# Last layer norm of a vision tower with routed experts: two halves of tiles, the reciprocal root as a GpSimd power, four stores

## What was changed

The last norm goes in two halves of eight tiles. Its reciprocal root is one `pow` of GpSimd per half, with a tile of -0.5 as exponent, in place of the steps on VectorE. ScalarE applies tiles 0 to 7 and 13 to 15, VectorE tiles 8 to 12. SyncE issues six of the eight loads and ScalarE's queue two. The output goes out in four stores of 256 KB. The constants of the waits on `zeros` rise by one for the new memset.

```diff
@@ -187,6 +187,7 @@
+        minus_half = sb("minus_half", [P, 8])
@@ -291,6 +292,8 @@
+        var_ok = sem("var_ok")
+        rstd_ok = sem("rstd_ok")
@@ -324,7 +327,7 @@
-                sp.wait_ge(zeros, 2)
+                sp.wait_ge(zeros, 3)
@@ -399,18 +402,22 @@
             with sp.Fori(EARLY_STEPS // U, rest) as j:
                 loads(j, place_row)
             loads(rest, place_row, range(2, U))
-            for a in range(2):
-                sp.wait_ge(added[a], rest * (8 * U) + (8 * U + 32))
-                for h in range(4):
-                    sp.dma_start(acc[:, a, 4 * h:4 * h + 4, :],
-                                 sums[a][0:TOKENS, :].rearrange("(p t) d -> p t d", t=TILES)[:, 4 * h:4 * h + 4, :]
-                                 ).then_inc(sums_in[h], 16)
-            H = TILES // 2
-            for h in range(2):
-                sp.wait_ge(fin_ok, h + 1)
-                sp.wait_ge(fin_act, h + 1)
-                sp.dma_start(out[:, h * H:(h + 1) * H, :], acc[:, 0, h * H:(h + 1) * H, :]).then_inc(out_done, 16)
-            sp.wait_ge(out_done, 32)
+            def load_sums(dma, a, quarters):
+                for h in quarters:
+                    dma.dma_start(acc[:, a, 4 * h:4 * h + 4, :],
+                                  sums[a][0:TOKENS, :].rearrange("(p t) d -> p t d", t=TILES)[:, 4 * h:4 * h + 4, :]
+                                  ).then_inc(sums_in[h], 16)
+
+            sp.wait_ge(added[0], rest * (8 * U) + (8 * U + 32))
+            load_sums(sp, 0, range(4))
+            sp.wait_ge(added[1], rest * (8 * U) + (8 * U + 32))
+            load_sums(sp, 1, (0, 1))
+            for h, ready in ((0, (fin_act, 1)), (1, (fin_act, 2)), (2, (fin_ok, 1)), (3, (fin_ok, 2))):
+                sp.wait_ge(*ready)
+                if h == 3:
+                    sp.wait_ge(fin_act, 3)
+                sp.dma_start(out[:, 4 * h:4 * h + 4, :], acc[:, 0, 4 * h:4 * h + 4, :]).then_inc(out_done, 16)
+            sp.wait_ge(out_done, 64)
 
         @block.gpsimd
         def _(pool):
@@ -434,6 +441,7 @@
                                          (steps16[:, :], [[P, TILES + 1]], 0, 0)):
                 pool.iota(dst, pattern=pat, base=start, channel_multiplier=mul,
                           allow_small_or_imprecise_dtypes=True).then_inc(ident_ok, 1)
+            pool.memset(minus_half[:, :], -0.5).then_inc(zeros, 1)
             pool.memset(kblk[:, :, :], 0.0).then_inc(zeros, 1)
             pool.memset(vblkT[:, :, :], 0.0).then_inc(zeros, 1)
             pool.memset(qT[:, QT:QT + IMG], 0.0).then_inc(zeros, 1)
@@ -498,6 +506,10 @@
                 pool.wait_ge(sums_in[h], 32)
                 pool.tensor_tensor(acc[:, 0, 4 * h:4 * h + 4, :], acc[:, 0, 4 * h:4 * h + 4, :],
                                    acc[:, 1, 4 * h:4 * h + 4, :], ALU.add).then_inc(summed[h - 2], 1)
+            for h in range(2):
+                pool.wait_ge(var_ok, h + 1)
+                pool.tensor_tensor(rstdb[:, 8 * h:8 * h + 8], veps[:, 8 * h:8 * h + 8], minus_half[:, :],
+                                   ALU.pow).then_inc(rstd_ok, 1)
 
         @block.scalar
         def _(ac):
@@ -656,9 +668,14 @@
             with ac.Fori(EARLY_STEPS // U, rest) as j:
                 hidden(j, expert_row)
             hidden(rest, expert_row, last=True)
-            ac.wait_ge(shift_ok, 1)
-            for h in range(2):
-                for t in range(h * 8 + LAST_DVE, h * 8 + 8):
+            ac.wait_ge(added[1], rest * (8 * U) + (8 * U + 32))
+            for h in (2, 3):
+                ac.dma_start(acc[:, 1, 4 * h:4 * h + 4, :],
+                             sums[1][0:TOKENS, :].rearrange("(p t) d -> p t d", t=TILES)[:, 4 * h:4 * h + 4, :]
+                             ).then_inc(sums_in[h], 16)
+            for n, tiles in enumerate((range(0, 4), range(4, 8), range(8 + LAST_DVE, 16))):
+                ac.wait_ge(shift_ok, 2 if n == 2 else 1)
+                for t in tiles:
                     last = ac.activation(acc[:, 0, t, :], acc[:, 0, t, :], ACT.Identity, bias=shift[:, t:t + 1],
                                          scale=rstdb[:, t:t + 1])
                 last.then_inc(fin_act, 1)
@@ -999,28 +1016,40 @@
                 results(j, expert_row)
             results(rest, expert_row, last=True)
 
-            H = TILES // 2
+            def moments(tiles):
+                for t in tiles:
+                    step(nc.vector.bn_stats(st6b[:, t, :], acc[:, 0, t, :]))
+
+            def variances(h):
+                settled()
+                for t in range(8 * h, 8 * h + 8):
+                    step(nc.vector.bn_aggr(mvb[:, t, :], st6b[:, t, :]))
+                settled()
+                nc.vector.tensor_scalar(veps[:, 8 * h:8 * h + 8], mvb[:, 8 * h:8 * h + 8, 1], LN_EPS, None, ALU.add
+                                        ).then_inc(var_ok, 1)
+
+            def shifts(h):
+                dve.wait_ge(rstd_ok, h + 1)
+                nc.vector.scalar_tensor_tensor(out=shift[:, 8 * h:8 * h + 8], in0=mvb[:, 8 * h:8 * h + 8, 0],
+                                               scalar=-1.0, in1=rstdb[:, 8 * h:8 * h + 8],
+                                               op0=ALU.mult, op1=ALU.mult).then_inc(shift_ok, 1)
+
             for h in range(2):
                 dve.wait_ge(sums_in[h], 32)
                 step(nc.vector.tensor_tensor(acc[:, 0, 4 * h:4 * h + 4, :], acc[:, 0, 4 * h:4 * h + 4, :],
                                              acc[:, 1, 4 * h:4 * h + 4, :], ALU.add))
-            for h in range(4):
-                if h < 2:
-                    settled()
-                else:
-                    dve.wait_ge(summed[h - 2], 1)
-                for t in range(4 * h, 4 * h + 4):
-                    step(nc.vector.bn_stats(st6b[:, t, :], acc[:, 0, t, :]))
             settled()
-            for t in range(TILES):
-                step(nc.vector.bn_aggr(mvb[:, t, :], st6b[:, t, :]))
-            settled()
-            rsqrt(rstdb[:, :], mvb[:, :, 1], LN_EPS, TILES)
-
-            nc.vector.scalar_tensor_tensor(out=shift[:, :], in0=mvb[:, :, 0], scalar=-1.0,
-                                           in1=rstdb[:, :], op0=ALU.mult, op1=ALU.mult).then_inc(shift_ok, 1)
-            for h in range(2):
-                for t in range(h * H, h * H + LAST_DVE):
+            moments(range(0, 8))
+            variances(0)
+            dve.wait_ge(summed[0], 1)
+            moments(range(8, 12))
+            shifts(0)
+            dve.wait_ge(summed[1], 1)
+            moments(range(12, 16))
+            variances(1)
+            shifts(1)
+            for tiles in (range(8, 12), range(12, 8 + LAST_DVE)):
+                for t in tiles:
                     last = nc.vector.tensor_scalar(acc[:, 0, t, :], acc[:, 0, t, :], mvb[:, t, 0:1],
                                                    rstdb[:, t:t + 1], ALU.subtract, ALU.mult)
                 last.then_inc(fin_ok, 1)
@@ -1108,7 +1137,7 @@
                 pe.wait_ge(kblk_in, 128 * (q + 1))
                 pe.wait_ge(q_ok, q + 1)
                 pe.wait_ge(v_ok, q + 1)
-                pe.wait_ge(zeros, 4)
+                pe.wait_ge(zeros, 5)
                 for i in range(IPQ):
                     j, c = i // 4, i % 4
                     last = T.matmul(SC[j // 4][32 * c:32 * c + 32, (j % 4) * P:(j % 4 + 1) * P],
```

## What the kernel has to compute

```python
h = tok(x, ...)                     # shifted patches, 16x16 convolution, norm, dense
h = _layernorm(h + attn(h, ...))    # 8 heads, 16 tokens per image
h = _layernorm(h + ffn(h, ...))     # 16 experts of 128 -> 512 -> 128, routed per token

def _layernorm(x, axis=-1, eps=1e-05):
    m = jnp.mean(x, axis=axis, keepdims=True)
    v = jnp.var(x, axis=axis, keepdims=True)
    return (x - m) / jnp.sqrt(v + eps)
```

## Baseline

| | |
|---|---|
| time, median of 3 runs | 344.75 us (342.79 to 349.01) |
| time of the profiled execution | 341.75 us |
| its span | 339.9 us |
| mean granted TensorE clock | 0.93 |
| busy: PE / DVE / ACT / POOL | 261.3 / 170.2 / 132.7 / 150.2 us |
| last expert result issued (POOL, L479) | 316.85 us |
| first load of sums issued (SPq, L405) | 318.34 us |

### One profiled run, no edit

How to read it: one execution, slowest core, us unless ns; L and a number is a source line. 1 busy time by engine, 2 the same in 40 slices (tenths; PEclk the granted TensorE clock), 3 DMA queues, 4 the chain that set the end, 5 groups by cost and what they waited for, 6 DMA issues and landing times.

```text
span 339.9 us, 7257 instructions
## 1 busy us (share of the span) xinstructions
PE 261.3 (77%) x2094; PEld 211.5 (62%) x2095; DVE 170.2 (50%) x645; ACT 132.7 (39%) x205; POOL 150.2 (44%) x171
## 2 busy tenths in 40 slices
PE   0389888997985994988975598879999999998000
PEld 0134347755764773776542498779999999998000
DVE  0403424095858677199481544325555555554065
ACT  1003507428434750721111245435655555553002
POOL 8100000000037707734777778726666566666320
PEclk9999999999999999896989799979999999999655
DMA  6999628149477812100007314522343333332543
GB/s 191 307 322 353 250 65 348 29 113 265 150 244 244 314 29 81 48 7 27 29 10 124 91 45 64 83 34 42 50 54 53 50 50 50 52 50 28 125 138 123
DMA packets 37031, 40.24 MB, mean 118 GB/s; under 512 B 11189, under 2 KB 31187, under 8 KB 36625
## 3 DMA queue, kind: packets, MB, share of 16 engines
q1 hardware_dynamic: 27040, 34.48, 33.1%
q0 software_dynamic: 8384, 5.10, 11.3%
q10 hardware_dynamic: 1584, 0.39, 0.6%
HBM read 27.99 MB, written 12.40 MB: 119 GB/s over the span
## 4 chain that ended last, share of the span: by engine, by line
PE 44%; SPq 17%; DMA 13%; DVE 11%; ACT 8%; issue 5%; ACTq 2%; DVEq 0%; POOL 0%; POOLq 0%
PE bank L1267 19%; PE bank L1274 8%; SPq L331 6%; DMA wall<-in_xrim 5%; SPq L336 5%; DMA vblkT<-vT 4%; PE bank L1047 3%; PE bank L1127 3%; ACT vblk L570 2%; PE bank L1068 2%; DMA wall<-sums_odd 2%; PE bank L1134 2%; ACT rows L531 1%; PE bank L1085 1%; PE bank L1257 1%
## 5 line engine op out<-in xcount | busy, mean ns | idle before, releaser
L444 POOL DMA_INDIRECT lists<-rows,idx x64 | 63.0, 984 | 124.8 <-DVE idx L863 106.2
L1267 PE MATMUL bank<-kblk 128*128 128x128 f32 x640 | 82.3, 285 | 6.9 <-ACT kblk L637 4.2
L1267 PEld LDWEIGHTS bank<-kblk 128*128 128x128 f32 x640 | 78.3, 200 | 8.2 <-issue 8.2
L637 ACT ACTIVATE kblk<-wall 128x1024 f32 x40 | 42.2, 1057 | 21.5 <-issue 18.5
L627 ACT ACTIVATE vblkT<-bank 128x512 f32<-128x512 f32 x40 | 23.9, 597 | 52.8 <-PE bank L1267 52.8
L1047 PE MATMUL bank<-wall,wconv 128*128 128x512 f32 (+1 forms) x64 | 32.1, 648 | 14.9 <-DVE wconv L688 13.7
L1274 PE MATMUL bank<-wall,vblkT 128*128 x320 | 42.7, 277 | 0.7 <-DVE vblkT L937 0.7
L1274 PEld LDWEIGHTS bank<-wall,vblkT 128*128 128x128 f32 x320 | 39.1, 193 | 1.1 <-issue 0.9
L479 POOL DMA_INDIRECT sums_even<-kblk,ids x20 | 31.2, 1562 | 10.1 <-POOL waited L478 4.2
L479 POOL DMA_INDIRECT sums_odd<-kblk,ids x20 | 31.2, 1560 | 9.8 <-issue 8.6
L933 DVE COPY kblk<-bank 128x128 f32<-128x128 f32 x40 | 11.7, 292 | 44.2 <-PE bank L1257 44.2
(11 more groups left out here) (189 smaller groups left out, 328.1 us busy)
## 6 DMA issues: line engine op xcount, KB each, us to landing
wall<-in_wexp SPq DMA_DIRECT2D x16, 768.0 KB
wall<-in_xmain SPq DMA_DIRECT2D x3, 1536.0 KB, 10.0
kblk<-lists SPq DMA_DIRECT2D x40, 64.0 KB
wall<-in_taps SPq DMA_DIRECT2D x2, 960.0 KB, 8.6
wall<-in_xmain SPq DMA_DIRECT2D x2, 768.0 KB, 12.3
wall<-in_xrim SPq DMA_DIRECT2D x4, 384.0 KB, 12.9
sums_odd<-filler SPq DMA_DIRECT2D x1, 1088.0 KB, 5.5
kblk<-kT SPq DMA_DIRECT2D x32, 32.0 KB
```

What stands on the lines that cost most here:

```text
L444: pool.indirect_dma_start(out=lists, out_offset=bass.IndirectOffsetOnAxis(ap=idx[:, q, n:n + 1].bitcast(U32), axis=0), in_=rows[:, q * TPQ ...
L637: ac.activation(wcur[:, s, :], wall[:, bass.ds(e * WEXP, 2 * HID)], ACT.Copy).then_inc(wc_ok, 1)
L1267: last = T.matmul(bank[2 * s + c8 // HC][:, c8 % HC * P:(c8 % HC + 1) * P], wcur[:, s, c8 * P:(c8 + 1) * P], xT[:, s, :], start=True, stop ...
```

## Measured

The edit cost 2.0% of the run time.

| | before | after |
|---|---|---|
| time, median | 344.26 us (4 runs, 342.79 to 349.01) | 350.72 us (4 runs, 350.15 to 351.59) |
| ratio | | 1.0204, 95% interval 1.0157 to 1.0251 |
| profiled execution | 341.75 us, span 339.9 us | 350.31 us, span 348.5 us |
| mean granted TensorE clock | 0.93 | 0.91 |
| last `sums_odd` scatter issued (GpSimd) | 316.85 us | 322.15 us |

The kernel became slower by about 2%, and its time lies outside the forecast's range. The ratios leave out executions in which the clock was lower and the time longer throughout; the medians and ranges don't, so where such ones fell among a kernel's runs the ratio or the trace is read.

What follows compares the result with a forecast made beforehand. The prediction took the end as a serial tail of loads, adds, moments, root, application and stores. Gains of 1.7 (arithmetic), 0.3 (loads) and 0.3 (stores) made 2.3 us of 344.75; it predicted 342.6 us, range 340.6 to 345.0.

Steps and rivals of the forecast that it cites:

- What the end waits for: End of the kernel: the serial tail closes with the last store, 0.3 us earlier with 256 KB; nothing else runs.
- the arithmetic: Tail, VectorE's adds to last application: both ends meet near 335.1 us instead of 336.81, gaining 1.7 us.
- The price of the power: Reciprocal root on GpSimd: 1 us for each power, estimated from GpSimd's 1.25 us for 512 columns.
- The loads from two queues: Loads of sums_odd: second queue saves at most two issues but quarters compete; 0.3 us gain, perhaps nothing for the first quarter.
- The stores: Output at the end: last store took 2.7 us for 512 KB; with 256 KB 0.3 us less.
- The strongest way to the other side: Slow GpSimd power, both in the chain: at 4 us each, second half some 4 us later, about 346.5 us.

## Looking back

### Why the prediction was wrong

The forecast was 342.6 us, 0.7% less, within 340.6 to 345.0. The kernel took 350.72 us in its first runs, 2.0% more than the kernel before, and 346.56 us in later ones, 1.4% more than the runs beside them. What the change itself costs is read from the tail, from the last scatter of expert results to the end: it grew from 23.05 us to 26.35 and, in the later trace, to 27.0 us. The main cause is that SyncE waits 3.0 us at the end for GpSimd to close, where it waited 0.2 us.

**What the end waits for: the step that failed.** The forecast ended its sum with the landing of the last store. It never asked when GpSimd is done. The closing line of the block waits for all engines, and GpSimd's drain there (the instruction that closes its part) ends 6.9 to 7.0 us behind its last arithmetic, in all eight traces. Before, GpSimd's last work was its adds (329.41 us), the drain was over at 336.3 us and the stores at 339.5 us hid it. The change gives GpSimd a power at 339.67 to 341.31 us, 1.5 us ahead of the last application, and the drain runs to 348.3 us while the stores are done at 345.3 us. SyncE stands 3.0 us at the end where it stood 0.2 us. Of the 3.3 us that the tail grew by, 2.6 came behind the last application and 1.2 in the loads and adds, and the arithmetic gave 0.5 back; in the later trace it was 2.6, 1.8 and 0.5 of 3.9 us. The cause was shown by itself: one add of one element, put behind the last application of the kernel before, made that wait 4.5 us and the kernel 1.1% slower (interval 0.5% to 1.8%). Taking GpSimd's late work out of the kernel after, with the root worked out on VectorE in two halves, brought the wait back to 0.2 us; that kernel's tail was 27.65 us all the same, since its root and its late loads cost more than the wait had.

**The price of the power: mis-sized.** The forecast estimated 1 us for each power from GpSimd's add of 512 columns. It took 1.66 us for 8 columns, and a multiplication of the same operands 0.20 us, so the price is that of the power and not of the columns. VectorE stood idle for 1.0 us ahead of the first shift and 1.75 us ahead of the second. From VectorE's adds to the last application the forecast had 8.2 us, the kernel needed 9.4 us, and the kernel before 9.9 us: of 1.7 us expected 0.5 us came. With a multiplication in place of the power, which leaves the root out, this stretch took 7.8 us, and that kernel was level with the kernel before (ratio 1.0015, 0.9966 to 1.0064) though SyncE still waited 2.3 us at its end. So the change lost on both sides: the late GpSimd work exposed the drain, and the power's price took most of the gain that would have paid for it.

**The loads from two queues: wrong in sign.** The forecast gave them a gain of 0.3 us, though it named the competition between the quarters. In the four traces with two queues VectorE's first two adds ended 7.0 to 10.4 us after the first issue of a `sums_odd` load, in the four with one queue 6.4 to 7.1 us. What the second queue changes is the order: with it GpSimd could begin its adds 0.9 to 1.0 us ahead of VectorE's second (in the fourth of these traces, ahead of VectorE's first), with one queue VectorE had both of its quarters before GpSimd began in all four. With the loads alone put back on one queue the tail was 1.4 us shorter than in the repeat of the kernel after, 25.6 against 27.0 us. The times, 344.91 and 346.56 us, point the same way, but the intervals of the two ratios overlap, so they don't show it. Part of this is that GpSimd's adds then run together with VectorE's: VectorE's second add took 1.09 to 1.13 us instead of 0.69 in three of the traces, its two adds 2.46 us instead of 1.33 in the fourth, and GpSimd's two adds 2.92 to 3.24 us instead of 2.48. The Trainium skill, page "DMA: Bandwidth & Descriptors", section "Queues, rings and completion order", says that each DMA engine takes the queues that have work for it in turn, a packet at a time; by that rule the second pair would share the engines with the first, and the landings agree, 5.1 and 5.3 us for the two pairs. The page "SBUF — State Buffer" of the Trainium skill, section "Who interferes with whom", says that a VectorE instruction with two SBUF inputs contends with a GpSimd instruction that reads SBUF; the rows of the overlapping adds agree.

**The stores: about right.** A store of 256 KB landed 2.1 us after its issue against 2.7 us for 512 KB, and the last landing came 2.5 us behind the last application against 2.7 before; 0.3 us were forecast as the gain. Only, the end no longer waited for them: it waited for GpSimd.

**The strongest way to the other side.** The forecast named GpSimd, and the wrong property of it: a slow power, at 4 us each, and 346.5 us. The power was 1.66 us, and the loss came from the time that GpSimd needs to close after a late instruction, be it a power, a multiplication or an add of one element. The 346.5 us were also too low for their own condition. VectorE takes the second half's last moments only behind the first shift, so with both powers 3 us longer than counted the second half is ready nearly 6 us later and not 4, which makes about 348 us. And the forecast's sum, 344.75 less 2.3 us, is 342.45 us where it says 342.6.

**The rest of the first difference.** Of 8.6 us between the first two spans 5.3 us lay ahead of the last scatter. Run again, the unchanged kernel after issued that scatter at 314.63 us and not at 322.15, three other kernels with the same early part at 315.2 to 316.2 us, and the kernel before with only the new memset took 342.01 us, a ratio of 1.0021. So nothing ties these 5.3 us to the change. In the one trace that has them they are a later landing of the first pictures (2.1 us) and a stretch of mean granted clock 0.57 in the second convolution (1.7 us) besides smaller ones. The kernel before with the late add showed a lower clock at about the same place (0.74 from 24 to 28 us, 0.83 from 28 to 32 us), so this doesn't need the change. Why all four of the first executions were above 350 us, at a mean granted clock of 0.90 to 0.91, while the later ones were between 343.4 and 348.3, at 0.91 to 0.93, stays open. The tails of the two traces of the kernel after, 26.35 and 27.0 us, against 23.05 and 23.6 of the two kernels with the old tail undisturbed, give 2.8 to 3.9 us. That lies within the interval of the later ratio (0.5% to 2.4%, or 1.6 to 8.1 us) and below that of the first (1.6% to 2.5%, or 5.4 to 8.6 us), as it would if the first runs had lost something ahead of the tail as well.

What was not tried is a kernel with the halves, one load queue and no late GpSimd work whose root is also cheap.

### What to carry to other kernels

Ask of every engine when it issues its last instruction, not only of the one that ends the chain: an engine that closes slowly must be done early. Here GpSimd's last arithmetic has to end some 7 us ahead of the last store's landing, so short helper work near the end belongs elsewhere. Loads that one consumer needs first may be worth issuing ahead of the others in one queue: here the second queue saved issues of 0.43 us, and by the traces it took more than that from the landing that was waited for. And when a trace differs ahead of the change, run it again before explaining it.

### What the runs showed of the hardware

- GpSimd's drain at the close of the block ends 6.9 to 7.0 us behind its last arithmetic (eight traces), after adds of 128x512, a power or a multiplication of 128x8, and an add of one element. VectorE's took 1.5 or 2.8 us and ended with its work, and SyncE's took 0.013 us.
- The profile put SyncE's 3.0 us wait at the end down to TensorE's queue, which had been done for 26 us; the closing rows of each engine showed that GpSimd came last.
- A power on GpSimd takes 1.64 to 1.68 us on 128x8, a multiplication of the same operands 0.20 us.
- Twelve small VectorE steps of the root cost nearly as much on 8 columns (0.20 us each from start to start) as on 16 (0.21), so the root in two halves pays them twice: adds to last application 11.13 us against 9.87.
